# A recommendation tower: product steps of one or two tiles, stores from ScalarE's queue, and sums moved between engines

## What was changed

It has six parts. Steps of VectorE hold one or two tiles instead of up to four. ScalarE's queue issues the stores, in two calls, and for the first unit only the second of them. The transpose of unit u+2 moves from within layer 3 to just before the wait for x2. Four of the gathers move from after GpSimd's products of layer 3 to before them, and two others between the units. ScalarE sums layer 1 as it sums layer 3, and both in one pass from the accumulator; VectorE keeps the sum of layer 2 and the last sum of layer 3. The load of the base tile moves up by a unit. Copies of x for GpSimd that nobody reads, in the first two units, are left out. The diff, cut to its core:

```diff
-AHEAD = 5
-MIDDLE = 11
+EARLY = 4
+AHEAD = 7
...
 def steps_of(layer, u):
     if layer == 1:
-        return ((0, 1), (1, 1), (2, 1), (3, 1)) if u == 0 else ((0, 4),)
-    second = 1 if pool_tiles(layer, u) else 4
-    if layer == 2:
-        return (0, 2), (2, 2), (4, second), (8, 4), (12, 2), (14, 2)
-    return (0, 4), (4, second), (8, 4), (12, 4)
+        return ((0, 1), (1, 1), (2, 1), (3, 1)) if u == 0 else ((0, 2), (2, 2))
+    if not pool_tiles(layer, u):
+        return tuple((t, 2) for t in range(0, T, 2))
+    return (0, 2), (2, 2), (4, 1), (8, 2), (10, 2), (12, 2), (14, 2)
...
+def made_group(layer, u, g):
+    return max(made(layer, u, i) for i, (t, count) in enumerate(steps_of(layer, u)) if t // G == g)
...
@@ sync
-            for g in range(1, GROUPS):
-                load_group(0, g)
+            load_group(0, 1)
+            load_group(0, 2)
+            load_first(1)
+            load_group(0, 3)
             for u in range(LAST):
-                sp.wait_ge(turned, u + 2)
-                store(sp, u + 1)
-                load_first(u + 1)
                 if u >= 1:
-                    sp.wait_ge(prod_ready, made(3, u - 1, 2))
+                    sp.wait_ge(prod_ready, made_group(3, u - 1, 2))
                 load_group(u + 1, 0)
+                if u < HALVES:
+                    sp.wait_ge(*loaded(u + 1, 0))
...
                 load_group(u + 1, 2)
+                if u + 2 < UNITS:
+                    load_first(u + 2)
...
@@ gpsimd
             for u in range(LAST - 1):
                 products(u, 2)
-                if u + 2 < UNITS:
-                    gather(u + 2, slice(AHEAD, fields(u + 2)))
+                gather(u + 2, slice(AHEAD, None))
+                gather(u + 3, slice(0, EARLY))
                 products(u, 3)
-                if u + 3 < UNITS:
-                    gather(u + 3, slice(0, AHEAD))
+                gather(u + 3, slice(EARLY, AHEAD))
...
@@ vector
                 layer_1(u + 1)
-                sum_d(u, 0)
+                if 0 < u and u + 2 < UNITS:
+                    turn(u + 2)
                 dve.wait_ge(x_ready[1], u + 1)
                 if u + 1 < LAST:
                     for i in range(len(steps_of(3, u))):
-                        if i == (2 if u == 0 else 3) and u + 2 < UNITS:
-                            turn(u + 2)
+                        if i == 4 and u == 0:
+                            turn(2)
                         multiply(3, u, i, x2)
-                        if i == 2:
-                            sum_d(u, 1)
+                        if i == 3:
+                            sum_2(u)
...
@@ scalar
-            def sum_3(u):
-                act.wait_ge(relu_ready[2], u + 1)
-                kept = relu_out[2][:, 0:width(u) // 2].rearrange("p (c b e) -> p b c e", c=4, e=D // 4)
-                for b in range(samples(u)):
-                    last = nc.scalar.activation(kept[:, b, :, :], kept[:, b, :, :], ACT.Copy,
-                                                accum_out=z[:, 2, z_at(u) + b:z_at(u) + b + 1])
-                last.then_inc(summed[2], 1)
+            def sum_kept(u, layer, src):
                 if u:
                     act.wait_ge(summed[layer], u)
                 n = width(u) // 2
-                nc.scalar.activation(relu_out[layer][:, 0:n], src[:, 0:n], ACT.Relu).then_inc(relu_ready[layer], 1)
+                per_b = src[:, 0:n].rearrange("p (c b e) -> p b c e", c=4, e=D // 4)
+                to = relu_out[layer][:, 0:n].rearrange("p (b c e) -> p b c e", c=4, e=D // 4)
+                for b in range(samples(u)):
+                    last = nc.scalar.activation(to[:, b, :, :], per_b[:, b, :, :], ACT.Relu,
+                                                accum_out=z[:, layer, z_at(u) + b:z_at(u) + b + 1])
+                last.then_inc(summed[layer], 1)
...
+            def stores(u):
+                act.wait_ge(turned, u + 1)
+                store(act, u)
+                store_wrapped(act, u)
...
             def after_1(u):
                 src = acc[BANKS[1, u][0]]
                 act.wait_ge(square_free, u + 1)
                 spread_out(u, x1, src).then_inc(x_ready[0], 1)
-                spread_out(u, x1_pool, src).then_inc(x_pool_ready[0], 1)
-                keep(u, 0, src)
+                if u < 2:
+                    stores(u + 1)
+                if pool_tiles(2, u):
+                    spread_out(u, x1_pool, src).then_inc(x_pool_ready[0], 1)
+                sum_kept(u, 0, src)
 
             def after_2(u):
...
+                nc.scalar.activation(relu_out[1][:, 0:n], src[:, 0:n], ACT.Relu).then_inc(relu_2_ready, 1)
+                if 0 < u and u + 2 < UNITS:
+                    stores(u + 2)
...
@@ tensor
                 if before:
-                    pe.wait_ge(relu_ready[before[0] - 1], before[1] + 1)
+                    pe.wait_ge((summed[0], relu_2_ready, summed[2])[before[0] - 1], before[1] + 1)
```

More of the change, by code:

```diff
@@ L65, in steps_of, with order_of @@
     if layer == 1:
-        return ((0, 1), (1, 1), (2, 1), (3, 1)) if u == 0 else ((0, 4),)
-    second = 1 if pool_tiles(layer, u) else 4
-    if layer == 2:
-        return (0, 2), (2, 2), (4, second), (8, 4), (12, 2), (14, 2)
-    return (0, 4), (4, second), (8, 4), (12, 4)
-def order_of(layer, u):
-    if not pool_tiles(layer, u):
-        return [("step", i) for i in range(len(steps_of(layer, u)))]
-    if layer == 2:
[L78 to L85, removed]
+        return ((0, 1), (1, 1), (2, 1), (3, 1)) if u == 0 else ((0, 2), (2, 2))
+    if not pool_tiles(layer, u):
+        return tuple((t, 2) for t in range(0, T, 2))
+    return (0, 2), (2, 2), (4, 1), (8, 2), (10, 2), (12, 2), (14, 2)
+def order_of(layer, u):
+    steps = [("step", i) for i in range(len(steps_of(layer, u)))]
+    pool = [("pool", i) for i in range(len(pool_tiles(layer, u)))]
+    if not pool:
+        return steps
+    if layer == 2:
+        return steps[:2] + pool[:1] + steps[2:3] + pool[1:2] + steps[3:4] + pool[2:] + steps[4:]
+    return steps[:3] + pool[:1] + steps[3:4] + pool[1:2] + steps[4:5] + pool[2:] + steps[5:]
+CUT = 3
+CUT_ORDER = ([("step", 0), ("step", 1), ("step", 2), ("pool", 0), ("pool", 1), ("pool", 2)],
+             [("step", 3), ("step", 4), ("step", 5), ("step", 6)])
 def sequence():
@@ L147, in made, with pool_units @@
     return PLACES[layer, u, i % len(steps_of(layer, u))][0] + 1
+def made_group(layer, u, g):
+    return max(made(layer, u, i) for i, (t, count) in enumerate(steps_of(layer, u)) if t // G == g)
+def pool_units(layer, u):
+    return sum(1 for v in range(u + 1) if pool_tiles(layer, v))
 def used(layer, u):
@@ L235, in build @@
         x_pool_ready = [sem(f"x{l + 1}_pool_ready") for l in range(2)]
-        relu_ready = [sem(f"relu_ready{l}") for l in range(3)]
+        relu_2_ready, relu_last_ready = sem("relu_2_ready"), sem("relu_last_ready")
         summed = [sem(f"summed{l}") for l in range(3)]
@@ L278, in store, with store_wrapped @@
             engine.dma_start(to, src.to_broadcast([P, 2, n])).then_inc(scratch_in[u % 2], 16)
+        def store_wrapped(engine, u):
+            n = width(u) // 4
             to = scratch(u, 2 * M)
@@ L330, in _ @@
             sp.wait_ge(tile_in[1], 16)
-            for g in range(1, GROUPS):
-                load_group(0, g)
+            load_group(0, 1)
+            load_group(0, 2)
+            load_first(1)
+            load_group(0, 3)
             for u in range(LAST):
-                sp.wait_ge(turned, u + 2)
-                store(sp, u + 1)
-                load_first(u + 1)
                 if u >= 1:
-                    sp.wait_ge(prod_ready, made(3, u - 1, 2))
+                    sp.wait_ge(prod_ready, made_group(3, u - 1, 2))
                 load_group(u + 1, 0)
+                if u < HALVES:
+                    sp.wait_ge(*loaded(u + 1, 0))
                 if u >= 1:
-                    sp.wait_ge(prod_ready, made(3, u - 1, 3))
+                    sp.wait_ge(prod_ready, made_group(3, u - 1, 3))
                 load_group(u + 1, 1)
-                sp.wait_ge(prod_ready, made(3, u, 0))
+                sp.wait_ge(prod_ready, made_group(3, u, 0))
                 sp.wait_ge(square_ready, u + 1)
                 load_group(u + 1, 2)
-                sp.wait_ge(prod_ready, made(3, u, 1))
+                if u + 2 < UNITS:
+                    load_first(u + 2)
+                sp.wait_ge(prod_ready, made_group(3, u, 1))
                 if pool_tiles(3, u):
@@ L370, in gather @@
             def gather(u, part):
+                if u >= UNITS:
+                    return
                 if part.start == 0 and u >= 2:
@@ L382, in products @@
                 if pool_tiles(layer, u):
-                    pool.wait_ge(x_pool_ready[layer - 2], u + 1)
+                    pool.wait_ge(x_pool_ready[layer - 2], pool_units(layer, u))
                 for i, t in enumerate(pool_tiles(layer, u)):
@@ L435, in layer_1, with sum_d, sum_2 @@
                     multiply(1, u, i, x0)
```

(56 more changed lines are left out.)

## The computation

```python
x0 = e                                   # (1024, 32, 16)
xk = x0
for W in (W0, W1, W2):
    xk = relu(einsum('bmd,bhd,mhk->bkd', x0, xk, W))
    outs.append(sum(xk, axis=2))         # (1024, 64) each
h = concatenate(outs + [dense_ctx], axis=1)
y = relu(relu(h @ W_top1 + b_top1) @ W_top2 + b_top2) @ W_top3
```

## The kernel as it stood

| | before |
|---|---|
| median of 3 runs | 663.3 us |
| the profiled execution's own time | 658.72 us |
| its span in the trace | 656.9 us |
| TensorE (PE) busy | 569.1 us, 87% |
| VectorE (DVE) busy | 560.9 us, 85% |
| GpSimd (POOL) busy | 458.2 us, 70% |
| ScalarE (ACT) busy | 321.3 us, 49% |
| DMA, TensorE's granted clock | 233 GB/s on average, 0.98 |

### One profiled run, no edit

The page is one execution under the profiler, slowest core; times in us unless marked ns, Lnnn a source line. Parts: engine busy times, 40 slices in busy tenths (PEclk is TensorE's granted clock), DMA queues, the critical chain, the costliest instruction groups (busy, mean ns, idle before and its releaser), DMA issues.

```text
span 656.9 us, 7762 instructions
## 1 busy us (share of the span) xinstructions
PE 569.1 (87%) x2620; PEld 205.7 (31%) x2620; DVE 560.9 (85%) x245; ACT 321.3 (49%) x1333; POOL 458.2 (70%) x353
## 2 busy tenths in 40 slices
PE   0379698979999898989898989999998989897996
PEld 0145232323233333323232323333333323232332
DVE  0379799989899999999999999999999999989300
ACT  0224446434736556564736363736556565606121
POOL 6776578878598787888887979788888883444000
PEclk9989799979989999999999999999999999999999
DMA  3858785758577685858484867777685848444000
GB/s 98 271 174 320 289 335 210 275 188 306 232 277 293 240 330 194 303 220 329 176 326 184 310 245 278 293 278 292 238 331 192 342 182 339 163 177 89 1 0 0
DMA packets 29586, 153.03 MB, mean 233 GB/s; under 512 B 7487, under 2 KB 17579, under 8 KB 20971
## 3 DMA queue, kind: packets, MB, share of 16 engines
q1 hardware_dynamic: 19659, 149.11, 59.0%
q0 software_dynamic: 8192, 2.11, 2.5%
q10 hardware_dynamic: 1696, 1.32, 0.7%
HBM read 147.60 MB, written 4.92 MB: 232 GB/s over the span
## 4 chain that ended last, share of the span: by engine, by line
PE 44%; DVE 28%; issue 11%; DMA 9%; ACT 4%; POOL 3%; SPq 0%; POOLq 0%; DVEq 0%
PE acc L587 39%; DVE prod L427 25%; DMA spread<-x_scratch 4%; ACT x L490 4%; DMA x_scratch<-xt 2%; POOL rows L376 2%; PE x L660 2%; PE x L649 1%; DVE z L440 1%; POOL prod_pool L389 1%; DMA x_scratch_half<-xt 1%; DVE xt L416 1%; DMA rows<-table,ids_sb 1%; PE x L666 1%; PE x L653 0%
## 5 line engine op out<-in xcount | busy, mean ns | idle before, releaser
L427 DVE TENSOR_TENSOR prod<-spread,x 128x4096 f32<-128x4096 f32 (+3 forms) x190 | 532.5, 2862 | 36.6 <-issue 11.8
L587 PE MATMUL acc<-prod,w 128*64 128x512 f32 (+1 forms) x2076 | 449.6, 581 | 79.8 <-DVE prod L427 79.8
L376 POOL DMA_INDIRECT rows<-table,ids_sb x256 | 243.2, 950 | 76.8 <-issue 70.0
L587 PEld LDWEIGHTS acc<-prod,w 128*64 128x64 f32 x2076 | 160.4, 141 | 358.7 <-issue 320.2
L389 POOL TENSOR_TENSOR prod_pool<-spread,x_pool 128x1024 f32<-128x1024 f32 (+1 forms) x93 | 214.8, 2341 | 67.6 <-ACT x_pool L490 67.4
L490 ACT ACTIVATE x<-acc 64x512 f32<-64x512 f32 (+1 forms) x136 | 74.1, 545 | 88.4 <-PE acc L587 87.1
L506 ACT ACTIVATE relu_out<-acc 128x512 f32<-128x512 f32 (+1 forms) x51 | 29.2, 573 | 150.5 <-PE acc L587 149.6
L498 ACT ACTIVATE relu_out<-relu_out 128x16 f32<-128x16 f32 x480 | 95.3, 200 | 0.5
L587 PE MATMUL acc<-prod_pool,w 128*64 128x512 f32 (+1 forms) x372 | 89.8, 585 | 0.0
L498 ACT ACTIVATION_READ_ACCUMULATOR relu_out<-relu_out 128x1 f32 x480 | 89.8, 187 | 0.0
L490 ACT ACTIVATE x_pool<-acc 64x512 f32<-64x512 f32 (+1 forms) x136 | 77.1, 567 | 2.0
(11 more groups left out here) (21 smaller groups left out, 26.0 us busy)
## 6 DMA issues: line engine op xcount, KB each, us to landing
spread<-x_scratch SPq DMA_DIRECT2D x60, 2048.0 KB, 8.5
first<-x_scratch SPq DMA_DIRECT2D x15, 512.0 KB, 3.7
spread<-x_scratch_half SPq DMA_DIRECT2D x7, 1024.0 KB, 6.2
rows<-table,ids_sb POOLq DMA_INDIRECT x256
x_scratch<-xt SPq DMA_DIRECT2D x15, 256.0 KB
w<-w ACTq DMA_DIRECT2D x2, 512.0 KB, 5.3
spread<-x_scratch_half SPq DMA_DIRECT2D x4, 256.0 KB, 3.9
spread<-wt SPq DMA_DIRECT2D x2, 384.0 KB, 4.7
```

Of the source, the lines that this page charges most:

```text
L376: nc.gpsimd.indirect_dma_start(rows[u % 2][:, j * D:(j + 1) * D], None, table, bass.IndirectOffsetOnAxis(ap=index, axis=0)).then_inc(gathe ...
L427: nc.vector.tensor_tensor(prod[:, at:at + count, 0:n], tiles(u, t, count), x[:, 0:n].rearrange("p (a n) -> p a n", a=1).to_broadcast([P, c ...
L587: last = nc.tensor.matmul(parts(to[K * blk:K * blk + K, 0:n]), w, side(moving[:, 0:2 * n], blk), start=start, stop=stop)
```

## On the chip

Change in run time: -3.3%.

| | before | after |
|---|---|---|
| median | 664.98 us (4 runs) | 642.87 us (4 runs, 641.75 to 643.64) |
| ratio | | 0.9672, 95% interval 0.9624 to 0.9719 |
| span of the profiled execution | 656.9 us | 639.9 us |
| VectorE busy | 85% | 87% |
| TensorE busy | 87% | 90% |

The account below looks back on a forecast made before the run. The prediction took VectorE to set the pace in mid-run, its product steps and sums almost without a gap. Its terms summed as -11 -9 -7 -2 +5 +7 = -17, so 646 us, range 634 to 661.

Parts of the forecast that it names:

- x2 wait: VectorE before layer 3's first four-tile step: all 9 us of waiting for x2 go, as two-tile steps start TensorE's groups sooner.
- late gathers: GpSimd, nearly full at about 34 us a unit: with the transpose moved ahead, gathers may hold VectorE, charged 7 us.
- sums of layer 1: VectorE: 17 sums of layer 1 at 0.675 us are removed, about 11 us less.
- unnamed wait: VectorE, layer 1 of the first units: 11.8 us, taken as the base tile queuing behind the store; 7 us go.
- Two tiles less at the end: TensorE after the last step: two tiles left and not four, 2 us less.
- 87 more steps: VectorE: some 87 added steps at an estimated 0.06 us each, as neighbours overlap, 5 us more in all.
- way to lose that was named: ScalarE's second 32 sums hold the accumulator's bank; if twice as long, TensorE's layer 2 starts 2 us late, 15 units: 672 us.

## Looking back

### Why the prediction was right, and which of its terms were not

The forecast was 646 us and the time 642.87 us. The main cause: a unit in mid-run fell from 35.18 to 34.15 us, since the wait for x2 vanished and VectorE lost a sum of 0.6 us a unit and gained steps worth 0.24 us. Of the 17.0 us that the 13 middle units lost, 9.2 us are waits for x2, 4.1 us waits of layer 1 for the first group of tiles, 13 x 0.6 = 7.8 us sums; 13 x 0.24 = 3.1 us more for steps, 1.1 us for late rows and 0.4 us of x2 wait that is left go off that, which makes 16.5 us.

The start got 2.6 us longer and the end 2.6 us shorter. The account is of one execution before, of 658.72 us; it covers 17.0 of the 22.1 us between the medians. That the total came within 4 us of the forecast is in part luck: in the 13 middle units the sums gave 7.8 us and the waits for the first group 4.1 us, where 11 and 7 us were forecast for all units, and the start lost 2.6 us, while late gathers and the added steps cost less than was charged. The terms one by one:

- **The x2 wait, forecast as 9 us by smaller steps: right, and the heart of it.** With the small steps alone in the old kernel the wait was gone, a unit took 34.74 us, and the kernel 652.3 us (ratio 0.9832).
- **The sums of layer 1, forecast as 11 us: right only beside the steps.** With the sums alone in the old kernel nothing was gained (ratio 0.9991): VectorE had done that sum in time in which x2 wasn't there yet, and now waited 1.2 us and not 0.66 us. Once the steps had removed the wait, the sum was worth its 0.6 us a unit: put back alone in the new kernel, it made a unit 34.75 us long. The forecast added the two terms as if each stood alone; together they come out nearly so, but "11 us removed" by the sums is wrong without the steps.
- **The unnamed wait, forecast to lose 7 us because the base tile no longer queues behind the store: it fell from 11.8 to 4.1 us, but for another load and in part in another place.** It was the first group of tiles that layer 1 waited for: in the old kernel it starts 0.06 us behind ScalarE's square of that group. The group comes sooner since SyncE no longer waits for the store (109.3 us before, 6.2 us after); with the small steps alone the unnamed waits were 14.4 us, and with only the stores put back on SyncE 11.1 us. 4.1 us of the gain lie in the middle units, where such a wait had also left TensorE idle for 4.1 us and its clock at 0.73 for the next 9.5 us. The first units waited for other loads and for the accumulator's bank instead, and the start got 2.6 us longer.
- **Two tiles less at the end, 2 us: 2.6 us measured** from the last layer 3 but one to the end.
- **87 more steps, forecast as 5 us: right, as far as measured.** In the middle 65 of them cost 3.1 us; the other 22, in the first and last units, aren't priced. A unit of before without its wait and without the sum would take 35.18 - 0.66 - 0.60 = 33.92 us; after the change it took 34.15 us with 5 more steps, so 0.05 us each; the difference of the mean durations, 0.14 us, would have been three times too much. The Trainium skill (page "VectorE: DVE Perf Modes", section on the TRN2 errata) says that each instruction pays a fixed extra cost, and its formula for an f32 sum of two tensors gives, as an estimate, 0.16 us; the durations come near that, while the time from start to start here doesn't, since neighbours overlap by about 0.1 us.
- **Late gathers, forecast as 7 us: 2.5 us**, in two transposes of full units; over the whole span the waits for rows rose from 11.6 to 15.4 us. What kept them in time is that gathers had moved forward: with the order of the gathers put back the kernel took 666.4 us, with some 3.85 us of waiting in most second units.
- **The way to lose that was named, sums that hold the accumulator's bank, happened twice, and not in mid-run.** TensorE waited 3.2 us for the bank in the first full unit, with the clock at 0.81 in the 9 us behind, and 2.6 us near the end, with no fall of the clock. In the middle units it didn't come: a round of 32 sums took 5.4 us, less than the 6.4 us of before, where twice as long was feared. Its price was also added up wrongly: 2 us in each of 15 units on top of 646 us is 676 us, and not 672. Copying to SBUF first and summing then gave 637.3 us, with a ratio (0.9482 to 0.9698) whose interval overlaps that of the change.

Two things that the forecast didn't hold decide how much the parts are worth. With the wide steps put back alone the kernel took 682.6 us, slower than the old one: TensorE idled 2.5 us a unit, its granted clock fell to 0.50 for 5 us, and a unit took 37.55 us. One extra matmul a unit in that gap held the clock at 1.00 and gave 648.1 us; the unit and the 20 matmuls behind the gap both got 2.91 us shorter by it. The Trainium skill ("TensorE: Matmul & The Clock Gate", section "HAM oscillation — how this bites in real kernels") describes this pattern, a pause in each stage after which each stage starts at the low clock; the trace agrees, with 7.42 us for 20 matmuls against 4.51 us. And with the transpose put back, or the stores put back on SyncE, the kernel took 657.8 us either way: SyncE waited for the store with the next loads behind it. With the transpose put back the store went out late but had landed 2.4 us later; with the stores on SyncE, right behind the 2 MB load of a group, 8.7 us passed. The page "DMA: Bandwidth & Descriptors" of the Trainium skill (section "Issuing engines are not separate DMA queues") says that another issuing engine saves only issue time. Here it is worth more than that, 657.8 against 642.9 us: SyncE's own program no longer stands behind the store, and the store no longer goes out behind a group's load.

What is left open: whether the 8.7 us come from the queue or from the load that moves at the same time, what brings TensorE's idle time to 2.5 us with the wide steps where the old kernel had 1.28 and 1.02 us, and why the start's loads trade one wait for another. The earlier load of the base tile and the copies left out were not undone alone.

### What to carry to other kernels

Work in front of a wait is free: before moving it to another engine, ask whether the wait gets shorter, and shorten that first. Where a stage repeats, follow the loop that closes on itself, and count per instruction what it adds from start to start, not its duration. Undo each part of a bundle alone: here the parts hold each other up, and taking out one that was expected to cost 8 us cost 40.

### What the runs showed of the hardware

- An idle time of TensorE of 2.5 us in each unit brought the granted clock to 0.50 for 5 us, though TensorE had worked for over 30 us without a gap just before. Two idle times of 1.28 and 1.02 us in the old kernel left it at 1.00, but so did a single one of 2.61 us near the end of the kernel after, while one of 4.1 us in the old kernel brought it to 0.73 for 9.5 us: the length of the idle time alone doesn't tell. One matmul on constants in the gap (1.07 us) kept the clock at 1.00.
- A round of 32 sums of 16 elements on ScalarE took 6.4 us from SBUF and 5.4 us from the accumulator, while the mean durations rose from 200 and 187 ns to 299 and 325 ns. The instructions overlap, so the mean misleads.
- VectorE's 128x2048 and 128x4096 products cost about 0.05 us more for each further step, from start to start, and 0.14 us by their durations.
- From the issue of a store to that of the load that waits for it 2.4 us passed when ScalarE issued the store with no load just ahead, and 8.7 us when SyncE issued it 0.6 us behind a 2 MB load.
- In mid-run GpSimd, with its gaps of 0.30 us between gathers, was as full as VectorE: freeing VectorE of another 0.6 us a unit brought a unit from 34.28 to 34.18 us on average.
